# The start of a second attention layer, written out by hand, with its first four normed rows made inside the first layer's last pair

## The chip, the cores and the metric

The kernel runs on one core of a Trainium2 chip. The metric is the device time of one execution in microseconds (us). Lower is better. The engines are TensorE (matmuls and transposes, results in PSUM), VectorE, ScalarE, GpSimd (in order each, each with a queue of its own) and SyncE, whose queue SP issues the loads.

## The reference

The input is `x` with shape (32, 64, 256) and a context of the same shape, all float32. Two layers follow each other:

```python
# layer 0: cross attention, 8 heads of 64 channels over 256 positions
xn = (input - mu) * rsqrt(var + EPS) * gamma + beta      # mu, var over channels and positions
q, kv = Wq @ xn + bq, Wkv @ context + bkv
att = softmax(q * scale . k * scale)
x = input + Wo @ (att @ v) + bo
# layer 1: a decoder layer, rows of 256, 16 heads of 16, 64 tokens per sample
h = layernorm(x); q, k, v = split(h @ w_qkv + b_qkv)
x = x + attention(q, k, v, ltor_mask) @ w_ao + b_ao      # self
h = layernorm(x); q = h @ w_q + b_q; k, v = split(ctx @ w_kv + b_kv)
x = x + attention(q, k, v, cross_mask) @ w_co + b_co     # cross
x = x + gelu(layernorm(x) @ w1 + b1) @ w2 + b2
```

## The kernel before

Samples are handled in 16 pairs of 128 tokens; the result of layer 0, `x1` (called `tokens` in the profile), stays in SBUF. Products are made in float32 by a high and a low part of each operand, three matmuls for one product (L1607 to L1609, "wide" below: 256 columns), so that every operand is split: ScalarE makes the high part, VectorE the low one.

**Layer 0** (`layer0`) runs a software pipeline over pairs. Each pair has eight steps `d`. In step `d` of pair `p`, TensorE does `scores(p, d)`, then `weigh(p, d-1)`; the first needs the exponential `d-1` (ScalarE, L331), since it writes the same banks, and `weigh(d)` needs `normalise(d-2)` of VectorE. Beside these stand the next pair's projections and maxima. In the last pair (15) there is no next pair. Instead ScalarE and VectorE split the hidden weights there (`w_hid.split_high`, L855, after exponentials 1 and 3). After it TensorE folds biases with one-column matmuls (L797) and transposes the last output (L603), VectorE adds the residual (L442), and the block ends. All engines meet at the end of the block before the next one begins.

**Layer 1** (`layer1`) has steps `i` from -1 to 16, each with a self half and a cross half. Each engine runs the same list `half(i, ...)` with its own operations. In step `i` the self half has, by stage, queries and keys, values and scores of pair `i`, probabilities and weighted sum of pair `i-1`; norms of later pairs stand in the cross half (`norm_pairs`). A norm is a chain through engines: VectorE statistics (`bn_stats`, `bn_aggr`, plus epsilon), GpSimd power and scaling (`norm`, L1055 and L1057), ScalarE centring (`centre`, L1168, writes `self_xc`), TensorE transposes into bank T (L1793), ScalarE high part (L1175) and VectorE low part (L1366). Self rows are transposed for two pairs ("a double") at once, pairs 0 and 1 in step -1, 2 and 3 in step 0, 4 and 5 in step 1. One buffer of statistics serves one row after the other, so the second row's `bn_aggr` waits for the first's centring.

The mask is applied by VectorE (`apply_mask`, L1433, in two halves) and its additive term by GpSimd (`add_mask`, L1066); VectorE takes the maximum (L1388), GpSimd shifts (L1073), ScalarE takes exponentials (L1159, L1162), TensorE transposes them (L1679), ScalarE copies (L1194), TensorE weighs (L1725).

What precedes step 2, in TensorE's order: `bias_product` (32 one-column matmuls, L1588, on the hidden weights), transposes of double 0, queries and keys of double 0 in the one bank QK (two parts, the second waits for the copies of the first, L1640), values and scores of pair 0, transposes of double 1 and of the context (L1803), value biases (L1601), queries and keys of double 1, the rest of pair 0 and the start of pair 1, transposes of double 2. The order on each engine is written out by hand and nothing reorders it; a late instruction holds all behind it on its engine. The weights for q, k and v are split at the start of layer 1 (pieces 0 and 1), the others (`w_ao`, `w_q`, `w_kv`, `w_co`) after step -1.

## Time and profile before

| what | value |
|---|---|
| median of 3 runs | 829.63 us (827.91 to 831.42) |
| the profiled execution | 830.29 us |
| its span, first to last instruction | 828.4 us |
| mean granted TensorE clock | 0.973 of full |
| TensorE busy | 770.4 us (93% of the span) |
| VectorE, ScalarE, GpSimd busy | 552.7, 480.6, 366.9 us |
| layer 0 ends, layer 1 begins | about 450 us |

The busy time of TensorE counts matmuls that overlap as one stretch, so a busy engine is not at its peak. The granted clock is the share of full speed (1.00 is 2.4 GHz, 0.50 is 1.2 GHz). Times in the rows below are in us from the start of the span, durations of the timeline overlap a little where an engine has several instructions in flight.

### The profile page before, as it was taken

What the parts mean: (1) busy time and instruction counts of PE and PEld (TensorE: products, weight loads), DVE (VectorE), ACT (ScalarE), POOL (GpSimd) and SP (SyncE); (2) the same over time, 40 slices, a digit from 0 to 9 for tenths busy, and PEclk for the clock granted to TensorE, in tenths of its full rate; (3) what the DMA queues carried; (4) which work ended last, traced back from release to release, by engine and by line L of the source; (5) the groups of instructions that cost most, each with busy time, mean ns of one, the idle gap of its engine ahead of it and who ended that gap; (6) DMA issues with size and microseconds to landing.
All of it is one profiled execution on the core that took longest, in us unless ns stands there. A gap on an engine that the chain in (4) does not pass through costs nothing. (4 is left out here: it accounts for less than half of the span.)

```text
span 828.4 us, 28385 instructions
## 1 busy us (share of the span) xinstructions
PE 770.4 (93%) x11300; PEld 669.5 (81%) x11300; DVE 552.7 (67%) x1173; ACT 480.6 (58%) x955; POOL 366.9 (44%) x503
## 2 busy tenths in 40 slices
PE   4899999999999999999999468999999998799997
PEld 3588888888888888888888457888888887689997
DVE  2677777777777777677654446777777766665552
ACT  2255655556555565555653337787878777675452
POOL 3123342333433334333324335788887778512111
PEclk9999999999999999999998578999999999899999
DMA  7411101111011110110001000000000000000001
GB/s 197 92 35 34 35 4 35 35 34 34 3 34 35 34 34 9 29 35 9 10 10 59 15 14 16 4 18 17 18 4 16 19 4 5 3 2 27 27 13 39
DMA packets 31749, 22.73 MB, mean 27 GB/s; under 512 B 13777, under 2 KB 30801, under 8 KB 31633
## 3 DMA queue, kind: packets, MB, share of 16 engines
q1 hardware_dynamic: 28992, 20.51, 8.9%
q8 instruction: 91, 1.49, 0.8%
q10 hardware_dynamic: 2640, 0.53, 0.3%
q14 instruction: 26, 0.21, 0.1%
HBM read 18.67 MB, written 2.10 MB: 25 GB/s over the span
## 5 line engine op out<-in xcount | busy, mean ns | idle before, releaser
L418 DVE TENSOR_REDUCE nmax<-banks 128x4 f32<-128x1024 f32 x128 | 156.4, 1222 | 64.5 <-PE banks L538 64.4
L331 ACT ACTIVATE pt<-banks 128x1024 f32<-128x1024 f32 x128 | 131.1, 1025 | 112.8 <-PE banks L579 112.8
L595 PE MATMUL banks<-vw,pt 128*64 128x65 f32 x4096 | 147.6, 225 | 0.0
L595 PEld LDWEIGHTS banks<-vw,pt 128*64 128x64 f32 x4096 | 129.8, 138 | 17.1 <-ACT pt L331 0.2
L573 PE MATMUL banks<-qh,ch 64*128 64x256 f32 x512 | 91.9, 331 | 0.5 <-ACT pt L331 0.2
L573 PEld LDWEIGHTS banks<-qh,ch 64*128 64x128 f32 x512 | 54.0, 185 | 34.0 <-issue 30.8
L579 PE MATMUL banks<-nm,first_row 64*128 64x256 f32 x512 | 78.8, 279 | 0.0
L577 PE MATMUL banks<-ql,ch 64*128 64x256 f32 x512 | 78.7, 279 | 0.0
L575 PE MATMUL banks<-qh,cl 64*128 64x256 f32 x512 | 78.6, 279 | 0.0
L231 POOL TENSOR_TENSOR rstd<-veps,neghalf 128x2 f32<-128x2 f32 x16 | 11.3, 705 | 151.2 <-DVE veps L402 151.2
L317 ACT ACTIVATE qh<-banks,qbias 128x512 fp32r<-128x512 f32 x64 | 44.1, 689 | 58.4 <-PE banks L526 58.4
L409 DVE SCALAR_TENSOR_TENSOR ql<-banks,qbias,qh 128x512 fp32r<-128x512 f32 x64 | 47.9, 748 | 27.3 <-ACT qh L317 27.3
L538 PE MATMUL banks<-ch,qh 64*128 64x256 f32 x512 | 57.4, 290 | 3.4 <-DVE nmax L418 3.4
L436 DVE TENSOR_TENSOR yn<-banks,rden 128x256 f32<-128x256 f32 x128 | 54.3, 424 | 6.3
L263 POOL TENSOR_TENSOR ysum<-yn 128x512 f32<-128x512 f32 x32 | 40.9, 1277 | 32.8 <-DVE yn L436 29.7
L579 PEld LDWEIGHTS banks<-nm,first_row 64*128 64x128 f32 x512 | 54.5, 187 | 0.0
L575 PEld LDWEIGHTS banks<-qh,cl 64*128 64x128 f32 x512 | 54.5, 187 | 0.0
L577 PEld LDWEIGHTS banks<-ql,ch 64*128 64x128 f32 x512 | 54.2, 187 | 0.0
L1066 POOL TENSOR_TENSOR self_t<-self_t,ma_self 128x512 f32<-128x512 f32 x32 | 40.4, 1284 | 26.9 <-DVE self_t L1433 26.9
L538 PEld LDWEIGHTS banks<-ch,qh 64*128 64x128 f32 x512 | 44.4, 193 | 4.6 <-DVE nmax L418 2.6
L1262 ACT ACTIVATE w_raw<-banks,bias_hidden 128x256 f32<-128x256 f32 x64 | 26.8, 470 | 34.0 <-PE banks L1822 33.1
L324 ACT COPY vw<-banks 128x512 f32<-128x512 f32 x64 | 34.6, 590 | 18.5 <-PE banks L558 18.5
(281 smaller groups left out, 2167.8 us busy)
## 6 DMA issues: line engine op xcount, KB each, us to landing
xd<-in_x SPq DMA_DIRECT2D x32, 128.0 KB, 2.8
cd<-in_ctx SPq DMA_DIRECT2D x32, 128.0 KB, 2.8
w_raw<-in_L_xattn_w SPq DMA_DIRECT2D x2, 1024.0 KB, 5.4
xp<-in_x SPq DMA_DIRECT2D x16, 128.0 KB, 2.1
ctx_tokens<-in_ctx SPq DMA_DIRECT2D x16, 128.0 KB, 2.2
out<-self_pT SPq DMA_DIRECT2D x8, 256.0 KB, 2.1
nm<-nmaxt SPq DMA_DIRECT2D x64, 4.0 KB
w_qkv_raw<-in_L_xattn_w_qkv SPq DMA_DIRECT2D x1, 768.0 KB, 5.0
```

The lines of the kernel that those rows point to most:

```text
L263: nc.gpsimd.tensor_tensor(a, yv[:, 0:4], yv[:, 4:8], ALU.add).then_inc(s_ysum, 1)
L317: nc.scalar.activation(qh[:, p.par, j].rearrange("p n s -> p (n s)"), J[j % 2], ACT.Identity, bias=qbias[:, j:j + 1]).then_inc(s_qh, 1)
L331: nc.scalar.activation(pt[:, slot:slot + 2].rearrange("p e t q -> p e (t q)"), T, ACT.Exp).then_inc(s_exp, 1)
L409: nc.vector.scalar_tensor_tensor(ql[:, p.par, j].rearrange("p n s -> p (n s)"), J[j % 2], qbias[:, j:j + 1], qh[:, p.par, j].rearrange("p ...
L418: nc.vector.tensor_reduce(out=nmax[:, n, :, j], in_=M.rearrange("p e (t k) -> p e t k", t=QT), op=ALU.max, axis=AX.X, negate=True).then_in ...
L436: nc.vector.tensor_tensor(yn[:, n, a], yb[:, :, :, 0:C0], bc(rden[:, g % 2], 3, C0), ALU.mult).then_inc(s_yn, 1)
L538: last = mm(M[:, e, qt * D:(qt + 1) * D], qh[rows, p.par, j, n, qt * P:(qt + 1) * P], ch[rows, p.par, n], start=True, stop=True)
L573: mm(out[:, e], ch[rows, p.par, n, keys], qh[rows, p.par, j, n], start=True, stop=False)
L575: mm(out[:, e], cl[rows, p.par, n, keys], qh[rows, p.par, j, n], start=False, stop=False)
L577: mm(out[:, e], ch[rows, p.par, n, keys], ql[rows, p.par, j, n], start=False, stop=False)
L579: last = mm(out[:, e], first[rows], nm[rows, n, j], start=False, stop=True)
L595: last = mm(Y[d % 2][half * 64:half * 64 + 64, at:at + C0 + 1], pt[:, d % 2 * 2 + e, kt, queries:queries + 64], vw[:, p.par, n, kt, 2 * j ...
```

## The change

It has two parts. In layer 0's last pair, ScalarE, VectorE, GpSimd and TensorE now also make the normed, transposed and split rows of pairs 0 to 3 (both doubles), into buffers that belong to a new class `Rows` and outlive the block, with bank M (2 banks, free by then) for the transposes. The w_qkv weights are split there too, and the constants of layer 1 are set at the start of that pair instead of behind it. The splits of the hidden weights move one pair ahead on ScalarE (to steps 5 and 6 of pair 14) and to steps 4 and 6 on VectorE.

In layer 1 the steps -1, 0 and 1 are gone from the loop, which begins at 2. In their place each engine has a list written out. Its content is that of the old steps less the norms of pairs 0 to 3, in another order: the attention of pair 0 stands first, `bias_product` is cut in two and stands behind `weigh` of pair 0, the second part of queries and keys goes to bank Y, pair 1 uses the cross half's score buffer (`work`), the context is transposed early, `w_kv` is the first piece to be split. From step 2 on the loop is as before, but for one wait of `values` on `x` of an earlier pair. `Attention` takes its norm buffers from `Rows`; `self_queries`, `self_keys`, `cross_keys`, `context_high`, `context_low`, `cross_part`, `value_bias`, `transpose_self` and `transpose_context` are bodies that stood inline before. The core of the diff:

```diff
+        def root(k):
+            pool.wait_ge(rows.done["veps"], k + 1)
+            wait(pool, rows.done["xc"], k)
+            nc.gpsimd.tensor_tensor(rows.rstd[:], rows.veps[:], w_att.neghalf[:], ALU.pow).then_inc(rows.done["rstd"], 1)
+            pool.wait_ge(rows.done["rstd"], k + 1)
+            nc.gpsimd.tensor_scalar(rows.nmr[:], rows.mv[:, 0:1], rows.rstd[:], -1.0, ALU.mult, ALU.mult
+                                    ).then_inc(rows.done["nmr"], 1)
         def step(p):
             if exists(p, 1):
                 prepare_context(p.next())
                 pool.wait_ge(s_cl, p.idx + 2)
+            if last_pair(p):
+                w_att.set_constants(nc, pool)
+                pool.wait_ge(w_att.const, 7)
             if exists(p, -1):
                 sum_heads(p.next(-1), 1)
+            if last_pair(p):
+                for k in range(3):
+                    root(k)
...
-        w_att.set_constants(nc, pool)
+        root(3)
...
+        def centre(k):
+            act.wait_ge(rows.done["nmr"], k + 1)
+            act.wait_ge(s_x1, k + 1)
+            wait(act, rows.done["transposed"], k // 2)
+            nc.scalar.activation(rows.xc[:, k % 2], x1[:, k], ACT.Identity, bias=rows.nmr[:], scale=rows.rstd[:]
+                                 ).then_inc(rows.done["xc"], 1)
+        def row_high(d):
+            act.wait_ge(rows.done["transposed"], d + 1)
+            nc.scalar.copy(rows.hh[:, d].rearrange("p k t -> p (k t)"), M[:, d]).then_inc(rows.done["hh"], 1)
...
-                if d in (1, 3) and exists(p, 0) and not exists(p, 1):
-                    w_hid.split_high(nc, act, d // 2)
+                if d in (5, 6) and exists(p, 1) and not exists(p, 2):
+                    w_hid.split_high(nc, act, d - 5)
+                if d in (1, 2) and last_pair(p):
+                    w_att.split_high(nc, act, d - 1)
+                if d in (3, 4) and last_pair(p):
+                    centre(d - 3)
+                if d == 6 and last_pair(p):
+                    row_high(0)
+                    centre(2)
...
+        centre(3)
+        row_high(1)
...
+        def row_norm(k):
+            done = rows.done
+            dve.wait_ge(s_x1, k + 1)
+            wait(dve, done["mv"], k)
+            dve.sem_inc(s_tick, 1)
+            nc.vector.bn_stats(rows.bnst[:], x1[:, k]).then_inc(done["bnst"], 1)
+            dve.wait_ge(done["bnst"], k + 1)
+            wait(dve, done["xc"], k)
+            dve.sem_inc(s_tick, 1)
+            nc.vector.bn_aggr(rows.mv[:], rows.bnst[:]).then_inc(done["mv"], 1)
+            dve.wait_ge(done["mv"], k + 1)
+            wait(dve, done["rstd"], k)
+            nc.vector.tensor_scalar(rows.veps[:], rows.mv[:, 1:2], EPS, None, ALU.add).then_inc(done["veps"], 1)
+        def row_low(d):
+            dve.wait_ge(rows.done["hh"], d + 1)
+            nc.vector.tensor_tensor(rows.hl[:, d].rearrange("p k t -> p (k t)"), M[:, d],
+                                    rows.hh[:, d].rearrange("p k t -> p (k t)").bitcast(F32), ALU.subtract
+                                    ).then_inc(rows.done["hl"], 1)
...
-                if d in (3, 6) and exists(p, 0) and not exists(p, 1):
-                    w_hid.split_low(nc, dve, d // 3 - 1)
+                if d in (4, 6) and last_pair(p):
+                    w_hid.split_low(nc, dve, d // 2 - 2)
+                if d in (2, 3) and last_pair(p):
+                    row_norm(d - 2)
+                    w_att.split_low(nc, dve, d - 2)
+                if d == 5 and last_pair(p):
+                    row_norm(2)
+                if d == 7 and last_pair(p):
+                    row_low(0)
+                    row_norm(3)
...
+        row_low(1)
...
+        def transpose_rows(d):
+            pe.wait_ge(rows.done["xc"], 2 * d + 2)
+            pe.wait_ge(s_max, 8 * NP)
+            for kt in range(G):
+                for k in range(2):
+                    last = nc.tensor.transpose(M[:, d, (2 * kt + k) * TOK:(2 * kt + k + 1) * TOK],
+                                               rows.xc[:, k, kt * P:(kt + 1) * P], ident[:])
+            last.then_inc(rows.done["transposed"], 1)
...
+                if d == 5 and last_pair(p):
+                    transpose_rows(0)
...
         w_att.multiply_biases(nc, pe, T[:, 0])
+        transpose_rows(1)
...
-    FIRST, LAST = -1, NP
+    FIRST, LAST = 2, NP
...
+        if a.cross and p == Z:
+            return SELF
+        return CROSS if not a.cross and p == 1 else a
...
-        if i < 2:
-            return [2 * i + 2, 2 * i + 3]
...
+        norm(SELF, 4)
+        add_mask(SELF, 0, 0)
+        add_mask(SELF, 0, 1)
+        shift(SELF, 0)
+        add_mask(SELF, 1, 0)
+        add_mask(SELF, 1, 1)
+        pool.wait_ge(s_bof, 2)
+        residual(SELF, 0)
+        norm(SELF, 5)
+        shift(SELF, 1)
...
-        split(0, 2)
-        def after(i):
-            if i == -1:
-                split(2, 7)
-                act.wait_ge(s_bf, 4)
-                act.wait_ge(s_vz0, 6)
...
+        split(0, 1)
+        act.wait_ge(s_bf, 4)
+        self_queries(0, 0, QK)
+        split(1, 2)
+        self_queries(0, 1, Y)
+        act.wait_ge(s_vz0, 6)
+        v_copy(SELF, 0)
+        context_high(0)
+        v_copy(SELF, 1)
+        centre(SELF, 4)
+        split(2, 5)
+        self_queries(1, 0, QK)
+        for j in range(3):
+            exp(SELF, 0, j)
+        p_copy(SELF, 0, 0)
+        p_copy(SELF, 0, 1)
+        centre(SELF, 5)
+        y_high(SELF, 0)
+        self_high(2)
+        exp(SELF, 1, 0)
...
-            if p == 0 and not o.cross:
-                split(0, 2)
-            if p == 1 and not o.cross:
-                dve.wait_ge(w_mlp.multiplied, 1)
-                nc.vector.tensor_tensor(bias_h[:], w_mlp.product, bias_h[:], ALU.add).then_inc(s_mbf, 1)
...
+        split(0, 1)
+        self_keys(0, 0, QK)
+        split(1, 2)
+        self_keys(0, 1, Y)
+        norm(SELF, 4)
+        apply_mask(SELF, 0)
+        context_low(0)
+        maximum(SELF, 0, 0)
+        maximum(SELF, 0, 1)
+        self_keys(1, 0, QK)
+        apply_mask(SELF, 1)
+        dve.wait_ge(s_bo, 1)
+        for n in range(2):
+            nc.vector.tensor_tensor(bias_out[:, n], Y[:, n * D:(n + 1) * D], bias_out[:, n], ALU.add).then_inc(s_bof, 1)
+        cross_keys(0, 0, 0)
+        norm(SELF, 5)
+        maximum(SELF, 1, 0)
+        normalise(SELF, 0)
+        maximum(SELF, 1, 1)
+        y_low(SELF, 0)
+        dve.wait_ge(w_mlp.multiplied, 1)
+        nc.vector.tensor_tensor(bias_h[:], w_mlp.product, bias_h[:], ALU.add).then_inc(s_mbf, 1)
+        add_out(SELF, 0)
+        split(2, 5)
...
-        def after(i):
-            if i == -1:
-                pe.wait_ge(s_mbf, 1)
-                pe.wait_ge(s_lo, 2)
-                pe.wait_ge(s_bf, 4)
-            if i == 0:
-                for n, (bias, raw) in enumerate(((bias1, w.ao), (bias2, w.co))):
-                    for g in range(G):
-                        last = mm(Y[:, n * D:(n + 1) * D], bias[:, 2 * G + g:2 * G + g + 1].broadcast_to([P, TOK]),
-                                  raw[:, g], start=(g == 0), stop=(g == G - 1))
-                last.then_inc(s_bo, 1)
...
+                if not a.cross:
+                    wait(pe, done["x"], count(i - 1))
...
-        bias_product()
+        pe.wait_ge(s_lo, G)
+        for first in (True, False):
+            self_part(0, 0, first, QK)
+        for first in (True, False):
+            self_part(0, 1, first, Y)
+        values(SELF, 0)
+        transpose_context(0)
+        pe.wait_ge(s_bf, 2)
+        scores(SELF, 0)
+        pe.wait_ge(SELF.done["vz"], 4)
+        values(SELF, 1)
+        scores(SELF, 1)
+        for first in (True, False):
+            self_part(1, 0, first, QK)
+        value_bias()
+        pe.wait_ge(s_lo, G + 1)
+        pe.wait_ge(SELF.done["qs"], 3)
+        pe.wait_ge(SELF.done["kz"], 3)
+        cross_part(0, 0)
+        pe.wait_ge(SELF.done["masked"], 4)
+        transpose_p(SELF, 0, 0)
+        transpose_p(SELF, 0, 1)
+        pe.wait_ge(s_bof, 2)
+        weigh(SELF, 0)
+        pe.wait_ge(w_hid.loaded, 16 * len(w_hid.loads))
+        pe.wait_ge(CROSS.done["kz"], 1)
+        bias_product(0, M // 2)
+        transpose_y(SELF, 0)
+        bias_product(M // 2, M)
+        pe.wait_ge(s_ctl, 1)
+        transpose_self(2)
+        pe.wait_ge(s_lo, G + 2)
+        pe.wait_ge(SELF.done["yl"], 1)
+        pe.wait_ge(SELF.done["vz"], 8)
+        out_product(SELF)
+        pe.wait_ge(s_mbf, 1)
         for i in range(FIRST, LAST + 1):
             for stage in halves(i):
-                if i == 1 and stage[0].cross:
-                    pe.wait_ge(s_lo, 7)
+                if i == 2 and stage[0].cross:
+                    pe.wait_ge(s_lo, G + len(pieces))
```

## Rows read from the trace of the kernel before

**Rows 1.** Busy time by stretch, all engines, layer 0's last steps (us, busy, instructions, granted clock).
```profile
425.00:445.00 20.00, 19.73 (x423) 17.47 (x419) 8.99 (x21) 10.68 (x11) 6.53 (x13) 1.00 0.03 10
```

**Rows 2.** TensorE in order of time: start, us, instruction, idle before and its releaser.
```profile
445.04 2.84 PE L797 MATMUL banks<-ln_biases,w_qkv_raw 128*128 128x1 f32 x24
...
450.05 6.86 PE L1588 MATMUL banks<-ln_bias,w_raw 128*128 128x1 f32 x32 [1.00 <-PEq L1924]
...
476.03 1.09 PE L1793 MATMUL banks<-ident,self_xc 128*128 128x128 f32 x4 [7.25 <-ACT self_xc L1168]
...
495.60 1.09 PE L1793 MATMUL banks<-ident,self_xc 128*128 128x128 f32 x4 [4.43 <-ACT self_xc L1168]
496.34 0.56 PE L1607 MATMUL banks<-self_hh,w_qkv_high 128*128 128x256 f32 x1
...
504.35 0.30 PE L1607 MATMUL banks<-cross_hh,w_q_high 128*128 128x128 f32 x1 [0.39 <-DVE cross_hl L1416]
```

**Rows 3.** TensorE alone in short stretches: busy, matmuls, granted clock, DMA.
```profile
456.00:457.00 1.00, 1.00 (x6) 0.50 0.49 163
459.36:462.25 2.89, 2.89 (x12) 0.50 0.00 0
470.00:471.00 1.00, 0.00 (x0) 0.82 0.00 0
494.00:495.00 1.00, 0.00 (x0) 0.77 0.00 0
501.00:502.00 1.00, 1.00 (x12) 0.82 0.00 0
```

**Rows 4.** The chain that ended last, in order of time: start, us, what.
```profile
458.52 0.70 DVE self_hl L1366
...
462.38 0.48 ACT self_qs L1226
...
467.18 0.76 DVE self_kz L1373
...
468.08 0.77 PE banks L1747 x32
...
485.09 0.87 PE banks L1679 x8
...
486.67 1.08 PE banks L1725 x32
...
523.25 0.59 PE banks L1793 x4
```

**Rows 5.** VectorE in order of time, behind the border.
```profile
450.77 0.43 DVE L1350 BATCH_NORM_STATS2 self_bnst<-tokens 128x6 f32<-128x256 f32 x1 [0.16 <-DVE mask L1331]
...
451.64 1.94 DVE L862 SCALAR_TENSOR_TENSOR w_qkv_low<-w_qkv_raw,ln_scales,w_qkv_high 128x768 fp32r<-128x768 f32 x2
...
468.87 1.29 DVE L1433 TENSOR_TENSOR self_t<-banks,m_self 128x512 f32<-128x512 f32 x2 [0.94 <-PE banks L1747]
```

**Rows 6.** ScalarE in order of time, last pair and behind the border.
```profile
429.33 1.14 ACT L855 ACTIVATE w_high<-w_raw,ln_scale 128x1024 fp32r<-128x1024 f32 x1
430.85 1.02 ACT L331 ACTIVATE pt<-banks 128x1024 f32<-128x1024 f32 x1 [0.38 <-PE banks L579]
...
453.74 0.60 ACT L1168 ACTIVATE self_xc<-tokens,self_nmr,self_rstd 128x256 f32<-128x256 f32 x1 [2.11 <-POOL self_nmr L1057]
...
485.56 1.07 ACT L1194 COPY self_pT<-banks 128x512 f32<-128x512 f32 x2
```

**Rows 7.** GpSimd in order of time, behind the border.
```profile
451.80 1.27 POOL L1055 TENSOR_TENSOR self_rstd<-self_veps,neghalf 128x1 f32<-128x1 f32 x1 [3.32 <-DVE self_veps L1357]
...
469.75 2.48 POOL L1066 TENSOR_TENSOR self_t<-self_t,ma_self 128x512 f32<-128x512 f32 x2 [11.03 <-DVE self_t L1433]
472.18 0.56 POOL L1055 TENSOR_TENSOR self_rstd<-self_veps,neghalf 128x1 f32<-128x1 f32 x1
472.84 0.27 POOL L1057 TENSOR_SCALAR self_nmr<-self_mv,self_rstd 128x1 f32<-128x1 f32 x1
```

More of the change, by code:

```diff
@@ L135, in layer0, with last_pair @@
     halves = [slice(0, C0), slice(C0, P)]
+    def last_pair(p):
+        return exists(p, 0) and not exists(p, 1)
     s_zeros = sem("zeros_set")
@@ L715, in __init__ @@
         self.hl = sb(name + "_hl", [P, 1, G, TOK] if cross else [P, 2, G, 2 * TOK], F32R)
+        self.done = {what: sem(name + "_" + what) for what in (
+            "bnst", "mv", "veps", "rstd", "nmr", "xc", "transposed", "hh", "hl")}
+class Attention:
+    def __init__(self, name, sb, sem, rows):
+        cross = rows.cross
+        self.cross = cross
+        self.bnst, self.mv, self.nmr, self.veps, self.rstd = rows.bnst, rows.mv, rows.nmr, rows.veps, rows.rstd
+        self.xc, self.hh, self.hl = rows.xc, rows.hh, rows.hl
         self.qs = sb(name + "_qs", [P, 1, G, TOK] if cross else [P, 2, G, 2 * TOK], F32)
@@ L726, in __init__ @@
         self.xb = sb(name + "_xb", [P, D], F32)
-        self.done = {what: sem(name + "_" + what) for what in (
-            "bnst", "mv", "veps", "rstd", "nmr", "xc", "transposed", "hh", "hl", "q", "k", "qs", "kz", "v", "vz", "s", "masked",
+        self.done = dict(rows.done)
+        self.done.update({what: sem(name + "_" + what) for what in (
+            "q", "k", "qs", "kz", "v", "vz", "s", "masked",
             "mask_added", "nmax", "shifted", "exp", "p_transposed", "pT", "y", "rden", "yn", "yT", "yh", "yl", "o",
-            "xb", "x")}
+            "xb", "x")})
 def columns(v):
@@ L758, in __init__ @@
         self.neghalf = sb("neghalf1", [P, 1], F32)
+        self.qkv_hi, self.qkv_lo = sb("w_qkv_high", [P, G, 3 * D], F32R), sb("w_qkv_low", [P, G, 3 * D], F32R)
+        self.high, self.low = sem("w1_high"), sem("w1_low")
         self.const, self.multiplied = sem("const1_set"), sem("bias_product")
@@ L1113, in half @@
                 residual(a, b1)
+        for k, a in enumerate((SELF, CROSS)):
+            nc.gpsimd.memset(a.vz[:], 0.0).then_inc(s_vz0, 1)
+            pool.wait_ge(s_vz0, 3 * k + 1)
+            for h2 in range(2):
+                one = h2 * (HD + 1) + HD
+                nc.gpsimd.memset(a.vz[S * h2:S * h2 + S, :, :, :, one:one + 1], 1.0).then_inc(s_vz0, 1)
+                pool.wait_ge(s_vz0, 3 * k + h2 + 2)
+        norm(SELF, 4)
[8 more added lines that the diff above has]
+        shift(SELF, 1)
         for i in range(FIRST, LAST + 1):
@@ L1117, in _ @@
                 half(i, *stage)
-            after(i)
         mlp_rstd(0)
@@ L1180, in y_high, with self_queries, context_high @@
             nc.scalar.copy(o.yh[:].rearrange("p g t -> p (g t)"), Y[:, 0:G * TOK]).then_inc(o.done["yh"], 1)
+        def self_queries(d, g, bank):
+            act.wait_ge(SELF.done["k"], 2 * d + g + 1)
+            wait(act, SELF.done["s"], 2 * (d - 1))
+            nc.scalar.activation(SELF.qs[:, d % 2, g], bank[:, 0:2 * TOK], ACT.Identity,
+                                 bias=bias1[:, g:g + 1], scale=SCALE1).then_inc(SELF.done["qs"], 1)
+        def context_high(d):
+            act.wait_ge(s_ct, d + 1)
+            wait(act, CROSS.done["v"], 2 * (d - 1))
+            wait(act, CROSS.done["k"], 2 * (d - 1))
+            nc.scalar.copy(ctxh[:, d % 2].rearrange("p k t -> p (k t)"), T).then_inc(s_cth, 1)
         def cross_queries(p, keys):
@@ L1223, in half @@
                 for d, g in qk_parts(i):
[L1224 to L1227 removed]
+                    self_queries(d, g, QK)
             if pair(b1) is not None:
@@ L1333, in _ @@
         dve.wait_ge(s_m2, 1)
-        def after(i):
-            if i == -1:
-                split(2, 7)
-            if i == 0:
-                dve.wait_ge(s_bo, 1)
-                for n in range(2):
-                    nc.vector.tensor_tensor(bias_out[:, n], Y[:, n * D:(n + 1) * D], bias_out[:, n], ALU.add
-                                            ).then_inc(s_bof, 1)
         def norm(o, p):
@@ L1384, in maximum @@
                 wait(dve, odone["exp"], 3 * sm)
-            if j == 0 and last is not o:
+            if j == 0 and o.cross and sm == 0:
+                dve.wait_ge(SELF.done["shifted"], 4)
+                dve.wait_ge(SELF.done["exp"], 6)
+            if j == 0 and o.cross and last is SELF:
                 dve.wait_ge(SELF.done["shifted"], 2 * NP)
@@ L1421, in apply_mask @@
             done = a.done
-            t = work(a, p).t
-            if t is a.t:
+            last = work(a, p)
+            t = last.t
+            if last is a:
                 wait(dve, done["p_transposed"], 2 * p)
-            else:
+            if a.cross and p == 0:
+                dve.wait_ge(SELF.done["p_transposed"], 4)
+            if a.cross and last is SELF:
                 dve.wait_ge(SELF.done["p_transposed"], 2 * NP)
@@ L1581, in _, with bias_product @@
         pe.wait_ge(s_const, 7)
-        def bias_product():
-            pe.wait_ge(w_hid.loaded, 16 * len(w_hid.loads))
-            for m in range(M):
+        def bias_product(first, past):
+            for m in range(first, past):
                 for kt in range(G):
@@ L1668, in projections @@
             if ck_part(i) is not None and not first:
-                d, g = ck_part(i)
-                pe.wait_ge(s_ctl, d + 1)
-                for kt in range(G):
-                    last = cross_k(d, g, kt)
-                last.then_inc(CROSS.done["k"], 1)
+                cross_part(*ck_part(i))
         def transpose_p(a, p, j):
```

171 lines of the change are left out of this document (80 added, 91 removed).

## The prediction, made before the change was run

> **What bounds the kernel now.** I looked first at the granted clock and busy times by stretch, then at TensorE in order of time around the border between the layers, then at the chain of work that ended last, and at the timeline of the other engines for prices. The last 20 us of layer 0 have TensorE busy for 19.73 us at full clock [rows 1]: that stretch is full, and anything put into TensorE's queue there lengthens it. Behind the border it is different. TensorE runs the 32 one-column products of `bias_product` from 450.05 for 6.86 us, then stands idle for 7.25 us before the transposes of pairs 2 and 3 (476.03) and for 4.43 us before those of pairs 4 and 5 (495.60), both times released by ScalarE's centred rows, L1168 [rows 2]. By the code those rows wait for a loop through VectorE, GpSimd and ScalarE that stands behind the mask work of the pair before. The clock is also at half for much of it: 0.50 at 456, fallen again within the microsecond from 470 and within that from 494, risen within that from 501 [rows 3]. So a stretch from 450.05 to 496.34, where the self half of step 2 begins (first wide product), is bound by latency and not by work, and the change rewrites just this stretch. Everything from step 2 on is the same text before and after; I carry it over unchanged and compare where step 2 starts.
>
> **Layer 0's tail: what is added.** Into TensorE's full stretch come four transposes behind `weigh` 4 (`transpose_rows(0)`): 0.59 us [rows 4]. Behind the bias products come four more, 0.59, and the block now ends not with `residual` but with `row_low(1)`, 0.70 [rows 4]. Sum 1.9 us; TensorE begins layer 1 at 450.05 + 1.9 = 451.95.
>
> The other additions I cost at nothing, with this cover. Between two exponentials of the last pair ScalarE has 1.52 us (429.33 to 430.85); the `w_high` split of 1.14 that stands there now leaves 0.38 idle [rows 6]. A `w_qkv` split has three quarters of its columns, a centring takes 0.60 [rows 6], and `row_high(0)` with `centre(2)` is two such instructions, 1.2 at most: none is much longer than the split that fits. Uncovered, each costs what exceeds 1.5. The two `w_high` splits go to the pair before, behind its exponentials 5 and 6; a step there also holds the next pair's maxima on TensorE, so it is longer, and the bounds are 0 and 2.3, of which I take 0. VectorE gets, in the last pair, four norms of 0.9 (450.77 to the split at 451.64), two splits of 0.97 (1.94 for two) [rows 5] and a `row_low` of 0.70; it falls behind by up to 2 us, but `weigh(d)` only asks for `normalise(d-2)`, so it has a step of slack. GpSimd's `sum_heads` of image 0 moves behind three roots, but its only reader is `transpose_out` behind the bias products, over 4 us later. SP's queue is not touched there.
>
> One price is visible. GpSimd's power took 1.27 us at 451.80, while VectorE was in the `w_qkv_low` splits, and 0.56 at 472.18, without them [rows 5, 7]. The two are again neighbours in layer 0's last pair, so I count 1.27 for the first two roots. By my dates the centred row of pair 0 is needed at 434.2 and its scale is there at 433.4; for pair 1 it is 436.6 against 437.2, inside ScalarE's room (next exponential at 438.2). Hence nothing, with little to spare. The Trainium skill's page "SBUF — State Buffer" (section "Who interferes with whom") says that a VectorE instruction with two SBUF inputs and a GpSimd instruction that reads SBUF exclude each other for a whole instruction; the 1.27 beside 0.56 agrees with it. By that rule the third root would be held behind the second `w_low` split too, by about 1 us, which would still leave the sum as it is.
>
> **The new path behind the border**, in this order:
> - 24 wide products of `self_part(0,0)` and `(0,1)`, no wait between them since the second writes Y: twelve took 2.89 at half clock [rows 3], so 5.5 us, to 457.4. The clock came back some 5.6 us after the restart at 495.60 [rows 2, 3]; from 451.95 that is 457.5.
> - Queries 0.48 and keys 0.76 [rows 4] with hand-offs 0.2: 1.45, to 458.9. `values(0)` and the context's transposes lie beside it.
> - Scores 0.77 [rows 4], then GpSimd's norm of pair 4 (0.56 + 0.27, rows 7) stands in front of the mask term: 1.8, to 460.7.
> - `add_mask` 2.48 [rows 7], the second maximum, which reads as much as one half of the mask and is given the same 0.65 (1.29 for two, rows 5), hand-offs: 3.3, to 464.0.
> - Keys (1,0) 0.76 and the mask of pair 1, 1.29 [rows 5]: 2.1, to 466.1. TensorE meanwhile does values(1), scores(1), `self_part(1,0)`, the value biases and `cross_part(0,0)`, about 5 us at full clock, and is done near 465.8.
> - Eight transposes 0.87, the second probability copy 0.55 (half of 1.07, rows 6) and hand-offs, `weigh(0)` 1.08 [rows 4]: 3.0, to 469.1.
> - The 32 one-column products, now in two halves with `transpose_y(0)` between (two transposes, 0.3 at full, half of four's 0.59): 24 of the same kind took 2.84 at full clock [rows 2], so 3.8 at full and 6.86 at half [rows 2]. 4.15 to 7.5 us.
> - Four transposes, 0.59 at full and 1.09 at half [rows 4, 2], and six wide products, 1.4 at half (half of 2.89, rows 3) and by the same ratio 0.72 at full.
>
> With the clock full all through, step 2 starts at 474.6 instead of 496.34: 21.8 us earlier, and its self half, which took 8.0 us up to 504.35 with the clock at half for most of it [rows 2, 3], would take 6.6. That would be 23.2 us.
>
> **Which clock.** After its last wide work TensorE lost the full clock about 5 us later at the border (one-column products at 445.04, 24 in 2.84, so still full; at 450.05 32 in 6.86, so half), 1.9 us later (468.8 to 470.6, from the 0.82 of that row) and 3.3 us later (491.2 to 494.5, from the 0.77), and the one-column products from 450.05 to 456.9 did not bring it back [rows 2, 3]. In the new order nothing wide follows `weigh(0)` at 469.1 for over 4 us. With a lag of 1.9 the clock falls at 471.0: products 2.3 us longer, transposes and output product 1.2 longer, step 2 at 478.0, a gain of 18.4. With 3.3: step 2 at 476.6, a gain of 19.7. In both, step 2's self half is at half clock as it is now. I take 19.1, less 0.6 for some twenty hand-offs rounded down: 18.5. Against the profiled execution (830.29, its span 828.4 and 1.9 outside) that gives 811.8; its time is 0.66 above the median 829.63, so the median forecast is 811.1.
>
> **Rivals.**
> - *The clock holds through the one-column products* (as it did for nearly 5 us at the border), or holds over the border: 22 to 25 us, 805 to 808. Chance 0.2.
> - *The clock stays low longer*: it falls already around the transposes at 467 (products at 6.86, step 2 at 479.2, a gain of 17) and, at worst, is not back at 457.5, where `self_part(1,0)`, value biases and transposes add 3.6 us more: gain 13.5, less hand-offs 13. 813 to 817. Chance 0.15.
> - *A new wait in the written-out order*: VectorE's queue holds 21 groups in fixed order, and `norm(SELF,5)` or `cross_keys` ahead of `normalise(0)` could hold `weigh`'s followers. Each group is under 1.3 us; three in series cost 4: gain 14.5, 815. For it: VectorE has under 0.7 us free between 464 and 471 in my dates. Against: most of its inputs are ready. Chance 0.08.
> - *The change does not do it*: the rows come no earlier or the start of step 2 is bound by something I don't see (weights loaded, context tokens, a load issued at 451.8 and used at 458): within 0.5% of now. Chance 0.03.
> - *Slower*: ScalarE's centrings stand in front of exponentials 4, 5 and 7 of a full pair. If each waited 2.5 us past its room, TensorE would idle 7.5 us, and, with pauses of that length, the clock of the remaining 12 us of the pair would halve: 7.5 + 12 = 19.5, 830.6. It decides from about 2.5 us each; my margins are near 0.5, the waiting round trip is one step. A milder form (1 us each) gives 814. Chance 0.04 for the bad one.
>
> My forecast has 0.5.
>
> **How the numbers follow.** The likeliest case alone is 809.5 to 813.5. The range takes in most of the full-clock case at the lower end and low clock or one extra wait at the upper: 805.5 to 816.5. Faster by more than 0.5% (about 4 us, what a measurement can tell from no change) holds in all but the last two rivals and some of what I have not thought of: 0.93; within 0.5%: 0.03; slower: 0.04.
>
> **What would show it.** TensorE's idle waits of 7.25 and 4.43 us for centred rows are gone, and no wait behind the border is over 2 us. The first matmul of layer 1 is a wide one near 452. Exponentials in the last pair keep their 2.4 us period, except one step longer by 0.6. The clock row shows a rise near 457.5 and a fall between 469 and 474. The power of the first root takes 1.27. `bias_product`'s second half ends near 475. The distance from the first product of step 2 to the first `cross_q` product is near 8 us. I would be wrong if the last pair of layer 0 grew by more than 1 us, if the clock fell already in layer 0's tail, or if step 2 and later took a different time than now.

## The result, and the profile after

The changed kernel ran in 806.25 us (median of 4, 803.86 to 807.80) against 829.77 for the kernel before (median of 4): ratio 0.9719, 95% interval 0.9701 to 0.9737, a gain of 23.5 us. In two rounds of the experiments below, on two chips, it came to 809.70 and 809.97 (5 runs each) against 829.86 and 830.21: ratios 0.9755 (0.9729 to 0.9782) and 0.9754 (0.9731 to 0.9777), a gain of 20.2 both times. The forecast was 811.1, a gain of 18.5, with 805.5 to 816.5 as its range and 809.5 to 813.5 as the likeliest case; the first median lies in the range but below the likeliest case, the other two in both.

The profiled execution took 807.80 us, its span 806.0, with a mean granted clock of 0.987 (before 830.29, 828.4 and 0.973). TensorE around the border, in order of time (start, us, instruction, idle before and its releaser):

```profile
444.58 2.84 PE L900 MATMUL banks<-ln_biases,w_qkv_raw 128*128 128x1 f32 x24
447.28 1.55 PE L900 MATMUL banks<-ln_biases,w_q_raw 128*128 128x1 f32 x8
448.69 1.09 PE L679 MATMUL banks<-ident,self_xc 128*128 128x128 f32 x4
...
451.81 0.55 PE L1747 MATMUL banks<-self_hh,w_qkv_high 128*128 128x256 f32 x1 [1.59 <-PEq L2095]
...
458.71 0.70 PE L1897 MATMUL banks<-self_kz,self_qs 32*64 32x128 f32 x32
...
466.20 1.09 PE L1813 MATMUL banks<-ident,self_t 128*128 128x128 f32 x8
467.62 1.13 PE L1859 MATMUL banks<-self_vz,self_pT 128*64 128x34 f32 x32 [0.33 <-ACT self_pT L1305]
468.68 1.95 PE L1732 MATMUL banks<-ln_bias,w_raw 128*128 128x1 f32 x16
470.48 0.42 PE L1827 MATMUL banks<-ident,self_yn 128*128 128x128 f32 x2
470.74 2.71 PE L1732 MATMUL banks<-ln_bias,w_raw 128*128 128x1 f32 x16
473.31 1.09 PE L1867 MATMUL banks<-ident,self_xc 128*128 128x128 f32 x4
...
475.49 0.41 PE L1747 MATMUL banks<-self_hh,w_qkv_high 128*128 128x256 f32 x1
...
482.40 0.30 PE L1747 MATMUL banks<-cross_hh,w_q_high 128*128 128x128 f32 x1 [0.40 <-DVE cross_hl L1546]
```

These are the rows that answer to [rows 2]. The waits of 7.25 and 4.43 us for centred rows are gone. The 1.59 at the border is the longest wait left in this stretch: TensorE's sequencer (PEq) getting into layer 1, which was 1.00 before. The first product of layer 1 is a wide one; step 2 starts at 475.49 instead of 496.34. The granted clock in short stretches of the same execution (length, busy time of PE, PEld, DVE, ACT, POOL, granted clock, DMA), to set beside [rows 3]:

```profile
447.00:448.00 1.00, 1.00 (x9) 1.00 (x9) 0.00 (x0) 0.00 (x0) 0.92 (x2) 0.80 0.00 0
448.00:449.00 1.00, 1.00 (x6) 1.00 (x7) 0.00 (x0) 0.00 (x0) 0.02 (x1) 0.50 0.00 0
...
457.00:458.00 1.00, 1.00 (x7) 1.00 (x6) 0.19 (x1) 0.47 (x1) 0.00 (x0) 0.58 1.09 376
...
471.00:472.00 1.00, 1.00 (x9) 1.00 (x9) 0.42 (x1) 0.31 (x1) 0.27 (x1) 0.75 0.00 0
472.00:478.00 6.00, 6.00 (x29) 6.00 (x30) 2.32 (x6) 2.38 (x7) 0.00 (x0) 0.50 0.00 0
478.00:479.00 1.00, 1.00 (x11) 1.00 (x9) 0.94 (x4) 0.66 (x2) 0.53 (x1) 0.84 0.00 0
```

Two stretches at half clock, from about 447.6 to 457.8 and from 471.5 to 478.3, with full clock between. Before there were three: from about 450.2 to 467.2, 470.6 to 484.3 and 494.5 to 501.4.

**Where the 22.4 us of span come from.** Whole times hide this, because an execution also gains and loses elsewhere. So I cut each execution at three dates: A, the start of the second exponential of layer 0's last pair; B, the first output product of pair 2; C, that of pair 14. These are A and B and C of the kernel before, then of the changed one:

```profile
428.41 1.02 ACT L331 ACTIVATE pt<-banks 128x1024 f32<-128x1024 f32 x1 [1.44 <-PE banks L579]
519.74 0.37 PE L1607 MATMUL banks<-w_ao_high,self_yh 128*128 128x256 f32 x1
691.80 0.37 PE L1607 MATMUL banks<-w_ao_high,self_yh 128*128 128x256 f32 x1
```

```profile
427.47 1.02 ACT L360 ACTIVATE pt<-banks 128x1024 f32<-128x1024 f32 x1 [1.44 <-PE banks L646]
497.79 0.36 PE L1747 MATMUL banks<-w_ao_high,self_yh 128*128 128x256 f32 x1
669.97 0.36 PE L1747 MATMUL banks<-w_ao_high,self_yh 128*128 128x256 f32 x1
```

The same three dates of every profiled execution in this study (us; the gain is against 91.33):

| kernel | to A | A to B | gain | B to C | C to the end |
|---|---|---|---|---|---|
| before | 428.41 | 91.33 | | 172.06 | 136.6 |
| changed | 427.47 | 70.32 | 21.0 | 172.18 | 136.0 |
| x1, changed again | 428.37 | 69.00 | 22.3 | 172.18 | 136.7 |
| x9, changed, third time | 427.82 | 70.45 | 20.9 | 172.19 | 136.5 |
| x2, hidden products early | 427.88 | 68.51 | 22.8 | 172.16 | 138.1 |
| x3, layer 1's bias products early | 428.31 | 71.98 | 19.3 | 172.13 | 135.9 |
| x4, rows first | 428.01 | 69.34 | 22.0 | 172.16 | 135.8 |
| x10, rows first again | 427.33 | 67.34 | 24.0 | 172.15 | 135.9 |
| x11, rows first and hidden early | 428.10 | 69.46 | 21.9 | 172.17 | 135.8 |
| x5, no hidden products | 427.56 | 64.89 | 26.4 | 172.16 | 138.0 |
| x6, splits ahead of norms | 427.75 | 70.46 | 20.9 | 172.16 | 139.4 |
| x7, rows at layer 1's start | 427.68 | 78.96 | 12.4 | 172.06 | 136.4 |
| x8, rows early, old order | 428.56 | 81.00 | 10.3 | 172.07 | 137.4 |

The change is worth 21.0, 22.3 and 20.9 in its own stretch, 21.4 in the mean. B to C agrees within 0.13 us in all thirteen. What is left of a span's difference is the first 428 us (up to 1.2 us apart) and the end (up to 3.6 us apart: it is longest where the clock lies at half longest, for about 3 us in the first changed execution and about 17 in x6). The change puts two splits of hidden weights ahead of A, but they cost nothing: the exponentials from 387.70 to 428.41 before, and the same ones from 386.76 to 427.47 after, take 40.71 us both times. For the first changed execution: 21.0 + 0.94 ahead of A + 0.57 behind C - 0.12 = 22.4.

### The profile page after: what moved, and what is told of

Read it like the earlier page. It is cut to its first block and busy times, and to the rows that moved or that the text cites. A ratio compares the mean times of both kernels' runs of the same rounds, so it can differ in the third digit from the quotient of the medians.

```text
span 806.0 us, 28397 instructions
## 1 busy us (share of the span) xinstructions
PE 762.9 (95%) x11300; PEld 662.9 (82%) x11300; DVE 552.5 (69%) x1173; ACT 479.6 (60%) x955; POOL 368.8 (46%) x503
## 5 line engine op out<-in xcount | busy, mean ns | idle before, releaser
L360 ACT ACTIVATE pt<-banks 128x1024 f32<-128x1024 f32 x128 | 131.1, 1024 | 108.6 <-PE banks L646 108.6
L662 PEld LDWEIGHTS banks<-vw,pt 128*64 128x64 f32 x4096 | 129.8, 138 | 17.2 <-ACT pt L360 0.2
L353 ACT COPY vw<-banks 128x512 f32<-128x512 f32 x64 | 34.5, 590 | 17.2 <-PE banks L625 17.2
L257 POOL TENSOR_TENSOR cl<-cd,ch 128x512 fp32r<-128x512 f32 x16 | 20.7, 1291 | 48.4 <-ACT ch L328 45.4
```

What stands on the lines that cost most here:

```text
L360: nc.scalar.activation(pt[:, slot:slot + 2].rearrange("p e t q -> p e (t q)"), T, ACT.Exp).then_inc(s_exp, 1)
L662: last = mm(Y[d % 2][half * 64:half * 64 + 64, at:at + C0 + 1], pt[:, d % 2 * 2 + e, kt, queries:queries + 64], vw[:, p.par, n, kt, 2 * j ...
```

## The experiments

Each is an edit of the changed kernel. A to B is read against 69.9, the mean of its three executions, which themselves lie 1.5 us apart (69.00 to 70.45); a difference of that size in one execution shows nothing.

**x1, the changed kernel again**, no edit; the reference for x2 to x4.

> The changed kernel itself, five more times beside the kernel before. My account (the forecast's waits are right, and the clock's share of the gain differs from one execution to the next): 803.5 to 808, ratio 0.970 to 0.973, and over the executions a lower time goes with a higher mean granted clock, about 2 us from the lowest clock (0.987) to the highest (0.994). Rival (the time beyond my forecast came from somewhere steady, and the clock is the same in all): the executions agree within 0.5 us or their time does not follow the clock.

809.70 us (807.93 to 810.88), ratio 0.9755. A miss: 1.7 above my bracket. The other half held: a lower time goes with a higher mean clock, from 807.93 and 808.24 at 0.987 to 810.36 and 810.88 at 0.983. Only the fastest of the five has a trace. It differs from the first profiled execution (807.80, also 0.987) in when the clock falls (behind the border's products instead of in them), and its stretch was 1.3 shorter. So the smaller gain of the median goes with a lower mean clock; in which stretch those slower executions lost it, and why, stays open.

**x7, the rows at layer 1's start.** The written order is kept; the four norms, centrings and transposes and the splits of the rows go out of the last pair. The splits of `w_qkv` stay there. The part of ScalarE and TensorE:

```diff
-                if d in (3, 4) and last_pair(p):
-                    centre(d - 3)
-                if d == 6 and last_pair(p):
-                    row_high(0)
-                    centre(2)
...
-                if d == 5 and last_pair(p):
-                    transpose_rows(0)
...
+        centre(SELF, 0)
+        centre(SELF, 1)
+        row_high(0)
+        centre(SELF, 2)
+        centre(SELF, 3)
+        row_high(1)
```

> The written-out order of the change, but the rows of pairs 0 to 3 are made at the start of layer 1 in front of it (layer 0's last pair keeps only the splits). My account: four rows in series at 2.1 us each and two rounds of transposes, high and low part, 11 to 12 us in front of the first wide product, less 1.9 of layer 0's tail: 815.5 to 817. Rival (the written-out order is what counts and the rows would hide in the start of layer 1): under 809.

816.50 us (813.84 to 819.65), ratio 0.9848 (0.9812 to 0.9884), as expected; the first wide product comes 9.4 us later than the changed kernels' mean (33.12 against 23.75 from A). TensorE at the border:

```profile
455.03 1.08 PE L1996 MATMUL banks<-ident,self_xc 128*128 128x128 f32 x4 [6.67 <-ACT self_xc L1248]
460.03 1.12 PE L1996 MATMUL banks<-ident,self_xc 128*128 128x128 f32 x4 [3.92 <-ACT self_xc L1248]
460.80 0.56 PE L1750 MATMUL banks<-self_hh,w_qkv_high 128*128 128x256 f32 x1
```

Without the early rows TensorE stands idle for centred rows twice, 6.67 and 3.92, at the head of the layer. These are the rows of pairs 0 and 1, then 2 and 3; the two waits of before were for pairs 2 and 3, then 4 and 5.

**x8, the rows early, the old order.** Layer 0 as changed, layer 1 with the loop of before without the norms and rows of pairs 0 to 3.

```diff
-    FIRST, LAST = 2, NP
+    FIRST, LAST = -1, NP
```

> The other part alone: rows of pairs 0 to 3 in layer 0's last pair, but layer 1's steps -1, 0 and 1 in their old order with the norms of those pairs taken out. My account: the wait of 7.25 us goes and little else (the one-column products at the start stay at half clock, the queries' bank is still shared, the wait for pairs 4 and 5 of 4.43 us stays): a gain of 9 us on the kernel before, 820.5. Rival (the rows alone bring most of it): under 812.

820.74 us (820.14 to 823.38), ratio 0.9906 (0.9881 to 0.9932): the time as expected, the gain 7.7 where I had 9, as the kernel before ran in 828.44 in this round. TensorE's waits (line, releaser: sum, times, longest):

```profile
PE banks L1895 <- ACT self_xc L1272: 4.4, 1, 4.4
PE banks L1689 <- PEq L2026: 1.7, 1, 1.7
PE banks L1708 <- ACT self_qs L1330: 1.5, 1, 1.5
```

Of [rows 2]'s two waits the 7.25 is gone and the 4.43 stays. Early rows without the order gain 10.3 in the stretch, the order without early rows 12.4, both together 21.4: two parts that nearly add (22.7). The early splits of `w_qkv` are in both versions, so no run prices them alone; nor is the new order taken apart into its pieces.

**x2, the hidden bias' products in the last pair.** Its 32 one-column products stand ahead of three `weigh` steps and leave the place behind `weigh(0)`.

```diff
+            if last_pair(p) and d in (1, 3, 5):
+                w_hid.bias_product(nc, pe, Y[1][:, 320:328], 3 * (d // 2), min(3 * (d // 2) + 3, 8))
...
-        bias_product(0, M // 2)
-        bias_product(M // 2, M)
```

> The 32 one-column products of the hidden bias are made in layer 0's last pair, in front of weigh 1, 3 and 5. My account (one-column products behind weigh(0) go with the fall of the clock): the last pair grows by 3.8 us (32 x 0.118); behind weigh(0) the output product starts 3.0 us earlier, bound by normalise and the high and low parts, and the clock stays full from there into step 2, 2.5 us more. Net -1.7: 804.5. Rival (the clock falls there whatever stands between, since nothing wide follows weigh(0) for 2 us): -3.0 + 3.8 = +0.8, 807, and the granted clock still falls between 468 and 474.

809.95 us (806.77 to 812.54), ratio 0.9757: no gain over x1 in time, and above both 804.5 and the rival's 807. In the trace the last pair and the tail grow as priced (the first wide product 27.69 from A, against 23.75), and the clock doesn't fall behind `weigh(0)`; the output product starts at 473.70, at full clock:

```profile
468.00:472.00 4.00, 2.95 (x46) 2.42 (x45) 3.76 (x11) 1.85 (x6) 3.70 (x5) 1.00 0.00 0
472.00:480.00 8.00, 6.94 (x104) 6.08 (x104) 5.58 (x14) 6.29 (x17) 3.33 (x6) 1.00 0.01 2
```

```profile
473.04 0.63 PE L1869 MATMUL banks<-ident,self_xc 128*128 128x128 f32 x4 [0.34 <-ACT self_xc L1278]
473.70 0.36 PE L1749 MATMUL banks<-w_ao_high,self_yh 128*128 128x256 f32 x1
...
481.00 0.30 PE L1749 MATMUL banks<-cross_hh,w_q_high 128*128 128x128 f32 x1 [0.85 <-DVE cross_hl L1559]
```

From there to the first `cross_q` product it takes 7.30 us at full clock; the changed kernel takes 8.34 (474.06 to 482.40) with the clock at half for half of it, 7.99 in x1 and 8.77 in x9. TensorE now waits 0.85 for VectorE's `cross_hl` instead of 0.40. A to B is 1.4 below the mean, no more than the changed kernel's own scatter; the end of this execution was 1.4 to 2.1 longer than theirs.

**x5, no hidden products at all.** Leaves out the product of ln3's bias with w1, so the hidden bias lacks that term.

```diff
-        bias_product(0, M // 2)
-        bias_product(M // 2, M)
```

> The changed kernel without the 32 one-column products of the hidden bias (left out of the computation: ln3_b times w1). My account: they cost what TensorE does not otherwise wait for, 3.0 us, and with them goes the half clock behind them, 2.5: 800.7. Rival (only their own time, the clock falls all the same): 803.2.

806.19 us (804.59 to 806.93), ratio 0.9726 (0.9709 to 0.9744). In the stretch 5.0 below the mean, near the 5.5 expected; in time 2.4 against x1 and x9 (0.9726 against 0.9755) and nothing against the first result (0.9719), so 5.5 us above my 800.7: in time a miss. The end behind C was 138.0 in this execution, 1.6 more than the mean of the three, with the clock at half for about 14 us of it. The clock is full from 455 to beyond 499, and `weigh(0)` is followed thus:

```profile
468.33 0.41 PE L1817 MATMUL banks<-ident,self_yn 128*128 128x128 f32 x2 [0.96 <-DVE self_yn L1540]
469.10 0.63 PE L1857 MATMUL banks<-ident,self_xc 128*128 128x128 f32 x4 [0.36 <-ACT self_xc L1267]
```

Two waits that the products had covered come out, 0.96 and 0.36. So x2 and x5 agree: without one-column products between `weigh(0)` and the output product, the clock stayed full in both executions (x11 below is a third, in which it did not).

**x3, layer 1's own bias products in the last pair.** The 32 products of `multiply_biases` in front of three `weigh` steps.

```diff
+            if last_pair(p) and d in (2, 4, 6):
+                w_att.multiply_biases(nc, pe, Y[0][:, 320:352], 3 * (d // 2 - 1), min(3 * (d // 2), 8))
...
-        w_att.multiply_biases(nc, pe, T[:, 0])
```

> The 32 one-column products at the end of layer 0 go in front of weigh 2, 4 and 6 of the last pair. My account: at the end of layer 0 they stand beside GpSimd's sum of heads (to 448.0), so they are nearly free there; in the pair they cost 3.8 us and give back 1.5 to 2.0 at the end: 1.8 to 2.3 us slower than the changed kernel, 808. Rival (the products are what takes the clock at the border, so without them the first 24 wide products run at full clock): 2.7 us back on top, 805.5, and the clock row shows 1.00 through 452 to 456.

811.14 us (809.46 to 813.72), ratio 0.9779 (0.9746 to 0.9813); 1.4 above x1, with intervals that overlap, 2.1 more in the stretch. The trace points the way I expected, for the reason named: in the pair the products lengthen a full queue, and what they had covered at the border comes out as a wait for GpSimd's summed heads.

```profile
452.40 0.41 PE L672 MATMUL banks<-ident,ot 128*128 128x128 f32 x2 [2.93 <-POOL ot L272]
```

The clock still fell, at 453.4, over 6 us after the last one-column product: it doesn't need them at the border, so the rival doesn't hold.

**x6, `w_qkv` splits ahead of the norms** on VectorE, to see what GpSimd's small instructions do.

```diff
-                    row_norm(d - 2)
                     w_att.split_low(nc, dve, d - 2)
+                    row_norm(d - 2)
```

> In the last pair the two low splits of w_qkv stand in front of the norms of rows 0 and 1, not behind them. If VectorE's instruction with two SBUF inputs holds GpSimd up, GpSimd's power for these two rows falls from 1.27 and 1.21 us to 0.56, the second scaling from 1.35 to 0.27 (unless another split is beside it). Time of the kernel: unchanged within 0.3 us by my account (ScalarE waited 1.41 us for the second row's scale without delaying an exponential by more than 0.1). Rival (first use in a block makes the power slow): power 0 stays near 1.2.

808.38 us (806.77 to 811.81), ratio 0.9743 (0.9720 to 0.9767), 70.46 in the stretch: not to be told from the changed kernel, though 0.3 us is finer than these runs resolve. GpSimd in the changed kernel, then VectorE beside it:

```profile
430.59 1.21 POOL L278 TENSOR_TENSOR self_rstd<-self_veps,neghalf 128x1 f32<-128x1 f32 x1 [0.81 <-DVE self_veps L489]
431.90 0.26 POOL L280 TENSOR_SCALAR self_nmr<-self_mv,self_rstd 128x1 f32<-128x1 f32 x1
434.34 1.27 POOL L278 TENSOR_TENSOR self_rstd<-self_veps,neghalf 128x1 f32<-128x1 f32 x1 [2.18 <-DVE self_veps L489]
435.71 1.35 POOL L280 TENSOR_SCALAR self_nmr<-self_mv,self_rstd 128x1 f32<-128x1 f32 x1
```

```profile
430.36 1.01 DVE L965 SCALAR_TENSOR_TENSOR w_qkv_low<-w_qkv_raw,ln_scales,w_qkv_high 128x768 fp32r<-128x768 f32 x1
...
434.17 1.01 DVE L965 SCALAR_TENSOR_TENSOR w_qkv_low<-w_qkv_raw,ln_scales,w_qkv_high 128x768 fp32r<-128x768 f32 x1
...
435.65 1.28 DVE L965 SCALAR_TENSOR_TENSOR w_low<-w_raw,ln_scale,w_high 128x1024 fp32r<-128x1024 f32 x1
```

And x6, GpSimd, then VectorE:

```profile
431.89 0.57 POOL L278 TENSOR_TENSOR self_rstd<-self_veps,neghalf 128x1 f32<-128x1 f32 x1 [1.82 <-DVE self_veps L489]
...
439.09 1.29 POOL L267 TENSOR_TENSOR ysum<-yn 128x512 f32<-128x512 f32 x1
440.46 1.60 POOL L269 TENSOR_TENSOR ysum<-ysum 128x256 f32<-128x256 f32 x1
```

```profile
439.20 2.25 DVE L965 SCALAR_TENSOR_TENSOR w_low<-w_raw,ln_scale,w_high 128x1024 fp32r<-128x1024 f32 x1
```

With the split done at 430.9, before the root, the first power takes 0.57 instead of 1.21; the second takes 0.57 too, but its scaling still 1.14, beside the next split. And it goes both ways: where GpSimd's sums start 0.11 ahead of `w_low`, that split takes 2.25 instead of 1.28.

**x4 and x10, the second pair's rows first**: `transpose_rows(1)` ahead of the 32 products, `row_low(1)` ahead of `residual`.

```diff
+        transpose_rows(1)
         w_att.multiply_biases(nc, pe, T[:, 0])
-        transpose_rows(1)
```

> At the end of layer 0 the second four transposes go in front of the one-column products, and the low part of the rows in front of the residual. The sum of the tail said 0.59 + 0.59 + 0.70; if row_low(1) is on the path, the block ends with the residual and layer 1 starts 0.7 us earlier (0.6 to 1.2 with the transposes at full clock): 805.4. Rival (the end of the block is set by something else, such as the last transposes or a fixed distance between blocks measured from TensorE): no change.

> The rows of the second pair transposed ahead of the 32 one-column products and split on VectorE ahead of the residual, as in x4. There it came out 2.0 us below the changed kernel, with intervals that overlap. Theory one, it is worth what the transposes lose at half clock and what the rows wait for: 0.5 to 1.2 us below the changed kernel of this call. Theory two, the 2.0 us were the scatter of the executions: within 0.5 us of it.

> The changed kernel once more, on the same chip as the two that follow, so that these are read against it. Two chips have given it 0.972 and 0.976 of the kernel before. Expected here 0.972 to 0.977, a median of 806 to 810 us.

x4: 807.69 us (804.72 to 813.23), 2.0 below x1. x10: 807.46 (804.50 to 809.12), ratio 0.9725 (0.9703 to 0.9747), 2.5 below x9. x9, the changed kernel, came out at 809.97, ratio 0.9754, as expected. Both are further below than the 0.5 to 1.2 that I had worked out. Over both rounds the mean of 11 runs is 1.7 below that of 10, plus or minus 1.8; with the first result's four runs of the changed kernel it is 0.7, plus or minus 2. So a gain isn't shown. The traces show none at the border either: the sequencer's wait is 1.00 instead of 1.59 in both, but the transposes now wait 0.38 for ScalarE and the clock falls in the one-column products, and the first wide product comes 23.46 and 24.17 from A, against 24.34, 23.15 and 23.77 in the changed kernel. x10's lead in the stretch comes later and is the clock, which stayed full through all the products behind `weigh(0)` (1.84 instead of 2.71 for the second sixteen) and fell only at 471.7. TensorE in x10:

```profile
467.17 1.95 PE L1732 MATMUL banks<-ln_bias,w_raw 128*128 128x1 f32 x16
...
469.23 1.84 PE L1732 MATMUL banks<-ln_bias,w_raw 128*128 128x1 f32 x16
470.94 0.63 PE L1867 MATMUL banks<-ident,self_xc 128*128 128x128 f32 x4
```

**x11, x2 and x4 together.**

> x2 and x4 together: the second pair's rows first, and the layer's 16 one-column products of the hidden bias in the last pair. Theory one, the self half of step 2 is set by the queue of VectorE (residual, splits, norm, cross row), so the products' move is given back there, as in x2: equal to the rows first alone within 0.7 us. Theory two, the two add up and the prologue ends earlier by the 1 to 2 us that the products took there: 1 to 2 us below the rows first alone.

The 16 products named there are those of the code; the trace shows each of them as two, hence 32. 807.33 us (806.62 to 812.88), ratio 0.9733: equal to x10 in time, as theory one has it. But its clock fell once more, from 473.3 to 476.6, around the output product, with no one-column products there. So leaving them out is no guarantee, and what x2's move is worth (1.4 better in one pair of kernels, 1.1 worse than the mean of x4 and x10 in the other) stays open. No version here that computes the full result is shown to beat the changed kernel.

## Why the prediction was right, and where it was off

**The bound and the two waits: right.** The stretch from 450 to 496 was bound by latency: rows early alone (x8) take away the wait of 7.25, and the 4.43 goes only with the new order. The gain forecast before the allowance was 19.1 us; the stretch gave 21.4 in the mean of three. The 18.5 was short by 2.9; all misses below but the tail's have that sign.

**The dates**, counted from A in both traces (forecast dates less 428.41, dates of after less 427.47):

| event | forecast | changed |
|---|---|---|
| first wide product of layer 1 | 23.5 | 24.3 |
| scores of pair 0 | 30.5 | 31.2 |
| eight transposes | 37.7 | 38.7 |
| one-column products start | 40.7 | 41.2 |
| step 2 starts | 48.9 | 48.0 |
| first `cross_q` product | 56.9 | 54.9 |

- *Layer 0's tail, +1.9*: it was 2.7 here, 2.1 in x9 and 1.5 in x1. The last pair itself grew by 0.5 (A to the first one-column product 16.63 before, 17.11, 17.10 and 17.10 after), under the 1 us I named. In x1, where the clock held to 450, the three terms measure 0.5, 0.4 and 0.6, less than my 0.59, 0.59 and 0.70. The other 1.2 of this execution is the clock. I had named a fall in layer 0's tail as a sign that I was wrong, and it came, at 447.6 (x9: 448.6). It cost 0.5 in the eight products and the rest in the six transposes. I had let the clock at the border fall only with TensorE's idle time. x1 at full clock:

```profile
448.17 1.03 PE L900 MATMUL banks<-ln_biases,w_q_raw 128*128 128x1 f32 x8
449.07 0.64 PE L679 MATMUL banks<-ident,self_xc 128*128 128x128 f32 x4
```

- *The path to `weigh(0)`*: queries, keys, mask, second maximum and copies took 16.9 us from the first wide product, where I had 17.2. A chain of some fifteen terms priced from single rows held within 0.3 (0.5 and 1.2 in x1 and x9), in part because errors offset: up to the eight transposes it was 0.2 longer than forecast, from there to the one-column products 0.5 shorter. The clock came back 6.0 us after the first product (451.81 to 457.8), where I had 5.6; [rows 2, 3] give 5.8.
- *The one-column products and what follows to step 2*: 6.8 us against 8.2 (7.2 in x1, 8.0 in x9). The clock fell 2.8 us after `weigh(0)`, between my 1.9 and 3.3. The mis-sized part is the sum of busy times. Four transposes at half clock are busy 1.09, but the next product starts 0.75 after them (473.31 to 474.06); [rows 2] held that number, 495.60 to 496.34. That is 0.3 of the 1.4. The products are the rest: x10 shows 32 and two transposes in 3.77 at full clock (467.17 to 470.94), where I had 4.15 from the 2.84 that 24 are busy, though the next product starts 2.70 after them (444.58 to 447.28). So less was left to slow down when the clock fell. Where instructions overlap like this, the cost is from start to start.
- *Step 2's self half, 8.0*: 6.9 (475.49 to 482.40), and 6.6 and 7.3 in x1 and x9: over the three the largest miss, 1.1 us. The clock came back at 478.3, under 3 us into it, where before it came back at 501, 5 us in. I had carried the 8.0 over from before with its 5 us at half clock, while the fall and the return had both moved forward by over 20 us. The 6.6 that I had for full clock was near the truth (x2 and x5, at full clock, take 6.5).
- *The allowance of 0.6 for hand-offs*: not there. With it dropped, and the four items above, 18.5 becomes what the stretch shows: 18.5 + 0.6 + 1.1 + 1.4 + 0.3 less the 0.8 of the tail gives 21.1 against 21.0 in this execution.

**The costs put at nothing: right in the sum, with less room than I had worked out.** The two hidden splits moved to pair 14 cost nothing, as the 40.71 us above show. In the last pair ScalarE's second centring started at 437.10 and pushed one exponential to 437.60; the steps between exponentials from A on are 2.44, 2.34, 2.41, 2.94, 2.48 and 2.34 us. I had priced the powers at 1.27 (they took 1.21 and 1.27) and the scaling at its free 0.27; it took 1.35. So the scale of pair 1 was there 0.8 later than my date (9.6 us from A instead of 8.8), more than the room. The Trainium skill's page "SBUF — State Buffer" (section "Who interferes with whom") says that a VectorE instruction with two SBUF inputs and a GpSimd instruction that reads SBUF exclude each other for a whole instruction. By that rule the trace agrees: 1.35 for the scaling beside the first `w_low` split, and 1.17 behind the second `w_low` (439.48, where the root before it had run free in 0.55), so the microsecond that I gave the third root fell on its scaling; x6 shows both directions. The late exponential cost nothing visible: in x6 it starts on time (9.81 us from A, 9.80 before, 10.13 in the changed kernel), yet the last exponential comes 14.95 from A in both (14.47 before).

**The rivals.** The first median, 806.25, lies in the bounds of the clock that holds (805 to 808), though the clock did not hold in the execution with a trace (807.80, in the same bounds): the time alone would have named the wrong cause. In x10 it held longest, and the stretch gained 24.0. The long low clock came nearest in x9, at half for 10 us, and still gained 20.9, not 13 to 17. A new wait, no effect and a stalled last pair didn't show in any trace of the changed kernel.

## What to carry to other kernels

Where a stretch is bound by latency, lay the new order out term by term from single rows, but take start-to-start distances, and redo the clock for everything behind the edit, as a fall that moves forward brings its end forward too. Check the edit in its own stretch, between two dates on either side: that takes out what the rest of the execution gains and loses. But the stretch scatters as well, here by 1.5 us over three executions of one kernel and 2.0 over two of another, so a smaller effect needs several traces. Making inputs early and rewriting the order were worth 10 and 12 us apart and 21 together, so test the parts before calling one of them the cause.

## What the runs showed of the hardware

- The same instructions get the clock's fall at different times in different executions. Behind `weigh(0)` the clock was at half for 6.8 us in the first execution, about 10 in x9 (469.1 to 479.3) and 3.4 in x10 (471.7 to 475.1), and the time from the end of `weigh(0)` to the fall was 2.8, 1.5 and 4.5 us. In the first four runs mean clock and span go together: 0.987, 0.989, 0.994 and 0.994 with 806.0, 805.0, 803.6 and 802.0 us.
- GpSimd's 128x1 scaling took 0.26 alone and 1.35 beside VectorE's 1024-column split, its power 0.55 alone and 1.27 beside a 768-column split; a split beside GpSimd's sums took 2.25 instead of 1.28.
- A stretch of 172 us in mid-layer repeated within 0.13 us in thirteen executions.
